# Value products of both head groups in one block on four quarters of TensorE, odd heads in a ring bank

## The diff under test

`attend` runs once a batch for both groups. It goes through pairs of head pairs `e`; for each query segment it issues four products: for both `s`, an even head pair (`o = 0`) to output partitions 0 to 63 and an odd one (`o = 1`) to 64 to 127. `s = 0` writes `bank_o`, `s = 1` a ring bank, a new turn `"o"` in `A_ORDER`. So the output has its heads in another order over the partitions, and the rows of the output weight are loaded in that order, in four transfers. `project` waits for the copy of `bank_o` before its first and for that of the ring bank before its third quarter. The orders of all engines' stages are new, and the stages behind `attend` run one iteration later for some batches (`project` at -4 and -3 where it was at -2 and -1). The diff, cut to its core (the new orders of GpSimd, ScalarE and VectorE are left out):

```diff
-        T_ORDER = [("p1", -2), ("x", 1), ("k0", 0), ("p0", -1), ("q0", 0), ("q1", 0), ("k1", 0), ("p1", -1),
-                   ("x", 2), ("q0", 1), ("k0", 1), ("p0", 0), ("q1", 1), ("n0", -2), ("n1", -2), ("k1", 1)]
-
-        A_ORDER = [("m0", -4), ("m1", -4), ("q1", 0), ("k1", 0), ("v1", 0), ("v0", 0), ("q0", 1), ("k0", 1),
-                   ("q1", 1), ("k1", 1), ("v0", 1), ("v1", 1), ("q0", 2), ("k0", 2)]
+        T_ORDER = [("p0", -2), ("q1", -1), ("k0", -1), ("k1", -1), ("p1", -2), ("q0", 0), ("x", 1), ("q1", 0),
+                   ("n0", -4), ("n1", -4), ("p0", -1), ("k1", 0), ("k0", 0), ("p1", -1), ("x", 2), ("q0", 1)]
+
+        A_ORDER = [("q0", 0), ("k0", 0), ("q1", 0), ("v0", -1), ("k1", 0), ("v1", -1), ("o", -2), ("v0", 0),
+                   ("v1", 0), ("q0", 1), ("k0", 1), ("m0", -4), ("m1", -4), ("q1", 1), ("k1", 1), ("o", -1)]
...
-                w = w_o[ds(layer, 1), :, :].rearrange("a (c p) n -> p (a c) n", p=P)
-                sp.dma_start(wo[:, :, :], w).then_inc(w_ol, 16)
+                w = w_o[ds(layer, 1), :, :].rearrange("a (e o s d) n -> o s d (a e) n", o=2, s=2, d=HD)
+                for o in range(2):
+                    for s in range(2):
+                        sp.dma_start(wo[HD * o:HD * o + HD, PG * s:PG * s + PG, :], w[o, s]).then_inc(w_ol, 16)
...
-                act.wait_ge(O_filled, 2 * (2 * q + d) + g + 1)
-                act.activation(oT[:, d % 2, PG * g:PG * (g + 1), :], bank_o[:, :].rearrange("p (a n) -> p a n", a=PG),
-                               ACT.Copy).then_inc(O_copied, 1)
+                b = AR.bank("o", q, d)
+                act.wait_ge(A_filled[b], AR.after("o", q, d))
+                ins = act.activation(oT[:, d % 2, PG * g:PG * (g + 1), :],
+                                     [bank_o, bank_a[b]][g][:, :].rearrange("p (a n) -> p a n", a=PG), ACT.Copy)
+                if g == 0:
+                    ins.then_inc(O_copied, 1)
+                else:
+                    ins.then_inc(A_read[b], 2)
...
-            def attend(q, d, g):
+            def attend(q, d):
+
+
                 par = d % 2
-                n = 2 * (2 * q + d) + g
-                due(pe, O_copied, n)
-                pe.wait_ge(T_copied[TR.bank(f"p{g}", q, d)], TR.after(f"p{g}", q, d))
-                if g == 0:
-                    pe.wait_ge(v_slotted[par], 64 * (q + d // 2) + 64)
+                b = AR.bank("o", q, d)
+                due(pe, O_copied, 2 * q + d)
+                due(pe, A_read[b], 2 * AR.before("o", q, d))
+                for bt, n in TR.latest(["p0", "p1"], q, d):
+                    pe.wait_ge(T_copied[bt], TR.after(n, q, d))
+                pe.wait_ge(v_slotted[par], 64 * (q + d // 2) + 64)
 
                 pe.matmul(bank_o[:, 0:1], ident_b[:, :], ident_b[:, 0:1], start=True, stop=True)
...
-                for p in range(PG):
-                    c = HD * (PG * g + p)
+                for e in range(G * PG // 2):
                     for i, (queries, _) in enumerate(SEGMENTS):
                         for s in range(2):
-                            r = slice(64 * s, 64 * s + 64)
-                            ins = pe.matmul(bank_o[r, P * p + queries.start:P * p + queries.stop], rows[s][i][:, c:c + HD],
-                                            pT[r, g, p, queries], start=True, stop=True)
-                ins.then_inc(O_filled, 1)
+                            for o in range(2):
+                                p = 2 * e + o
+                                ins = pe.matmul([bank_o, bank_a[b]][s][64 * o:64 * o + 64, P * e + queries.start:P * e + queries.stop],
+                                                rows[s][i][:, HD * p:HD * p + HD], pT[64 * s:64 * s + 64, p // PG, p % PG, queries],
+                                                start=True, stop=True)
+                ins.then_inc(A_filled[b], 1)
...
-                if k % 2 == 0:
-                    pe.wait_ge(O_copied, 2 * (2 * q + d) + k // 2 + 1)
+                if k == 0:
+                    pe.wait_ge(O_copied, 2 * q + d + 1)
+                if k == 2:
+                    pe.wait_ge(A_read[AR.bank("o", q, d)], 2 * AR.after("o", q, d))
```

More of the change, by code:

```diff
@@ L219, in gated_stack @@
         P_normed = sem("probs_normed")
-        O_filled = sem("o_filled")
         O_copied = sem("o_copied")
@@ L337, in gated_stack @@
         Q_FIRST, Q_LAST = -1, 50
-        Q_LOOP = (3, 46)
+        Q_LOOP = (3, 47)
         TR, AR = Ring(T_ORDER, XT_END), Ring(A_ORDER, 0)
@@ L422, in slot_v @@
                 par = d % 2
-                for b, name in AR.latest(["v0", "v1"], q, d):
-                    sp.wait_ge(A_read[b], 2 * AR.after(name, q, d))
+                b = AR.bank("v1", q, d)
+                sp.wait_ge(A_read[b], 2 * AR.after("v1", q, d))
                 for s in range(2):
@@ L544, in body @@
             def body(q):
-                if on(q, -4):
-                    add_bias(q - 2)
+                if on(q, -1):
+                    add_k(q, -1, 1)
+                if on(q, -1):
+                    rsqrt_k(q, -1, 1)
+                if on(q, -1):
+                    scale_k(q, -1, 1)
                 if on(q, -1):
@@ L562, in body @@
                     add_k(q, 0, 1)
+                if on(q, -4):
+                    ln_rsqrt(q - 2)
                 if on(q, 0):
@@ L572, in body @@
                     add_k(q, 1, 0)
+                if on(q, -4):
+                    add_bias(q - 2)
                 if on(q, 1):
@@ L580, in body @@
                     add_q(q, 1, 1)
[L581 to L588, removed]
             for q in range(Q_FIRST, Q_LOOP[0]):
@@ L770, in body @@
             def body(q):
[L771 to L778, removed]
+                if on(q, -2):
+                    softmax_exp(q, -2, 1, 1)
+                if on(q, -3):
+                    copy_o(q, -3, 0)
+                if on(q, -3):
+                    copy_o(q, -3, 1)
+                if on(q, -1):
+                    copy_k(q, -1, 0)
+                if on(q, -1):
+                    copy_q(q, -1, 1)
+                if on(q, 0):
+                    square(q, 0, 0, 0)
+                if on(q, -1):
+                    copy_k(q, -1, 1)
+                if on(q, 0):
+                    square(q, 0, 0, 1)
+                if on(q, 0):
+                    square(q, 0, 1, 0)
+                if on(q, -1):
+                    copy_v(q, -1, 0)
+                if on(q, 0):
+                    copy_q(q, 0, 0)
                 if on(q, -1):
@@ L781, in body @@
                 if on(q, 0):
-                    square(q, 0, 1, 0)
+                    square(q, 0, 1, 1)
                 if on(q, -1):
                     softmax_exp(q, -1, 0, 1)
-                if on(q, 0):
-                    square(q, 0, 1, 1)
+                if on(q, 1):
+                    copy_x(q, 1)
+                if on(q, -1):
+                    copy_v(q, -1, 1)
+                if on(q, -2):
+                    copy_o(q, -2, 0)
+                if on(q, -2):
+                    copy_o(q, -2, 1)
+                if on(q, 0):
+                    copy_q(q, 0, 1)
+                if on(q, 0):
+                    copy_v(q, 0, 0)
+                if on(q, -1):
+                    softmax_exp(q, -1, 1, 0)
+                if on(q, -4):
+                    copy_xn(q - 2)
+                if on(q, -1):
+                    softmax_exp(q, -1, 1, 1)
                 if on(q, 0):
@@ L789, in body @@
                 if on(q, 0):
+                    copy_k(q, 0, 1)
+                if on(q, 0):
                     copy_k(q, 0, 0)
[L791 to L804, removed]
+                if on(q, -4):
+                    gelu(q - 2, 2)
                 if on(q, 1):
@@ L808, in body @@
                     square(q, 1, 0, 1)
-                if on(q, -1):
-                    copy_o(q, -1, 0)
                 if on(q, 2):
                     copy_x(q, 2)
-                if on(q, -1):
-                    copy_o(q, -1, 1)
+                if on(q, -4):
+                    gelu(q - 2, 0)
+                if on(q, 1):
+                    copy_q(q, 1, 0)
+                if on(q, -4):
+                    gelu(q - 2, 1)
                 if on(q, 0):
                     softmax_exp(q, 0, 0, 0)
+                if on(q, 1):
+                    square(q, 1, 1, 0)
                 if on(q, 0):
@@ L819, in body @@
                 if on(q, 1):
-                    square(q, 1, 1, 0)
-                if on(q, 1):
                     square(q, 1, 1, 1)
[L823 to L826, removed]
                 if on(q, 0):
                     softmax_exp(q, 0, 1, 0)
[L829 to L846, removed]
             for q in range(Q_FIRST, Q_LOOP[0]):
@@ L1172, in add_mlp @@
                     for j in range(NG):
-                        if q == max(PAIRS - NP + NP // NG * (j + 1) - 1, 44):
+                        if q == max(PAIRS - NP + NP // NG * (j + 1) - 1, 45):
                             finish(j)
@@ L1182, in body @@
```

(162 more changed lines are left out.)

## What the kernel has to compute

```python
def local_attention(q, k, v):
    ...
    bk2, bv2 = (look(bk), look(bv))
    ...
    sim = jnp.einsum('bhwie,bhwje->bhwij', bq, bk2) * QK_SCALE
    sim = jnp.where(mask, -jnp.finfo(sim.dtype).max, sim)
    attn = jax.nn.softmax(sim, -1)
    out = jnp.einsum('bhwij,bhwje->bhwie', attn, bv2)
    return out.reshape(b, h, n, d)

def attn_layer(x, Wqkv, qs, ksc, Wo):
    ...
    out = local_attention(q, k, v)
    out = out.transpose(0, 2, 1, 3).reshape(b, n, INNER)
    return out @ Wo
    ...
for i in range(DEPTH):
    x = attn_layer(shift_tokens(x), Wqkv[i], q_scale[i], k_scale[i], Wo[i]) + x
    x = ffn_layer(shift_tokens(x), ln_g[i], ln_b[i], W1[i], b1[i], W2[i], b2[i]) + x
```

## The kernel as it stood

| | |
|---|---|
| time, median of 3 (us) | 2023.2 (2023.15 to 2024.15) |
| the profiled execution, time / span (us) | 2023.0 / 2021.2 |
| TensorE matmul busy | 1915.5 us, 95% |
| TensorE weight load busy | 1433.6 us, 71% |
| VectorE busy | 1573.1 us, 78% |
| ScalarE busy | 1538.4 us, 76% |
| GpSimd busy | 1449.7 us, 72% |
| granted TensorE clock, mean | 0.979 of full |
| value products (L1507) in the chain that ended last | 14% of the span |

### Profiler output for the unedited kernel

How to read it: one execution, slowest core, us unless ns; L and a number is a source line. 1 busy time by engine, 2 the same in 40 slices (tenths; PEclk the granted TensorE clock), 3 DMA queues, 4 the chain that set the end, 5 groups by cost and what they waited for, 6 DMA issues and landing times.

```text
span 2021.2 us, 71901 instructions
## 1 busy us (share of the span) xinstructions
PE 1915.5 (95%) x26260; PEld 1433.6 (71%) x26260; DVE 1573.1 (78%) x3205; ACT 1538.4 (76%) x5067; POOL 1449.7 (72%) x1094
## 2 busy tenths in 40 slices
PE   4886999999999999999999999999999999999996
PEld 3663777777777777777777777777777777777775
DVE  3885778878878878878778778778878778788883
ACT  2544788888788888878878878878878878878874
POOL 1004877878878778778778778778778778778781
PEclk9887999999999999999999999999999999999998
DMA  5000110112111011111011111011111011111011
GB/s 156 12 0 11 33 31 24 31 31 62 42 31 27 25 39 54 42 31 31 21 42 52 42 31 31 21 42 52 42 31 31 21 48 45 42 31 31 21 34 32
DMA packets 53457, 73.53 MB, mean 36 GB/s; under 512 B 9216, under 2 KB 22682, under 8 KB 53280
## 3 DMA queue, kind: packets, MB, share of 16 engines
q1 hardware_dynamic: 52236, 71.66, 12.9%
q10 hardware_dynamic: 1172, 1.21, 0.2%
HBM read 21.46 MB, written 1.05 MB: 11 GB/s over the span
## 4 chain that ended last, share of the span: by engine, by line
PE 64%; DVE 17%; issue 15%; ACT 2%; POOL 1%; DVEq 0%; ACTq 0%; POOLq 0%
PE bank L1450 15%; PE bank L1507 14%; PE bank L1431 10%; PE bank L1483 10%; PE bank L1546 6%; PE bank L1520 6%; DVE rope_u L1076 4%; DVE ss L1085 3%; DVE xn L1150 2%; PE bank L1475 2%; DVE rope_t L1074 2%; DVE probs L1116 2%; ACT sq L700 1%; DVE st L1135 1%; DVE pT L1109 1%
## 5 line engine op out<-in xcount | busy, mean ns | idle before, releaser
L727 ACT ACTIVATE probs<-bank,nb,rs 128x64 f32<-128x64 f32 x1536 | 604.6, 437 | 4.7 <-DVE nb L1102 4.1
L1450 PE MATMUL bank<-wqkv,xsT 128*128 128x512 f32 x1152 | 587.4, 612 | 19.3 <-ACT sq L700 13.2
L509 POOL TENSOR_TENSOR qr<-rope_t,rope_u 128x512 f32<-128x512 f32 x192 | 249.8, 1301 | 217.7 <-ACT sq L700 217.7
L1074 DVE TENSOR_TENSOR rope_t<-bank,tabs 128x512 f32<-128x512 f32 x384 | 263.0, 685 | 163.4 <-PE bank L1450 162.7
L727 ACT ACTIVATION_READ_ACCUMULATOR probs<-bank,nb,rs 128x1 f32 x1536 | 367.3, 239 | 0.0
L521 POOL TENSOR_TENSOR rs<-ss,neghalf 128x8 f32<-128x8 f32 x192 | 315.7, 1644 | 56.5 <-DVE ss L1088 51.0
L516 POOL TENSOR_TENSOR k<-rope_t,rope_u 128x512 f32<-128x512 f32 x192 | 280.8, 1463 | 65.1 <-ACT sq L700 65.1
L533 POOL TENSOR_TENSOR rs<-ss,neghalf 128x8 f32<-128x8 f32 x192 | 314.9, 1640 | 0.0
L700 ACT ACTIVATE sq<-bank 128x512 f32<-128x512 f32 x384 | 231.5, 604 | 101.5 <-DVE rope_u L1076 94.4
L1507 PE MATMUL bank<-pT,xp 64*64 64x64 f32 (+1 forms) x3072 | 306.5, 227 | 0.0
L1507 PE MATMUL bank<-pT,xpT 64*64 64x32 f32 (+1 forms) x6144 | 303.8, 217 | 0.0
(11 more groups left out here) (151 smaller groups left out, 3187.1 us busy)
## 6 DMA issues: line engine op xcount, KB each, us to landing
xpT<-xp SPq DMA_DIRECT2D x384, 128.0 KB, 2.4
wqkv<-in_L_ffn_Wqkv SPq DMA_DIRECT2D x36, 256.0 KB, 2.9
wo<-in_L_ffn_Wo SPq DMA_DIRECT2D x6, 512.0 KB, 3.6
ctx_g<-in_ctx SPq DMA_DIRECT2D x4, 512.0 KB, 3.9
w<-in_L_ffn_W SPq DMA_DIRECT2D x6, 341.0 KB, 2.9
mask_r<-in_mask_BxS_fk ACTq DMA_DIRECT2D x1, 1024.0 KB
out<-x SPq DMA_DIRECT2D x4, 256.0 KB, 2.8
w<-in_L_ffn_W SPq DMA_DIRECT2D x6, 128.0 KB
```

The costliest lines, as they stand in the source:

```text
L727: ins = act.activation(probs[:, g, p, s, :], bank_s[s][:, c:c + SLOTS], ACT.Exp, bias=nb[:, g, p, s:s + 1], scale=rs[:, par, g, 0, h:h + 1 ...
L1074: dve.tensor_tensor(tc_[:, w, :].rearrange("p (h d) -> p h d", d=HD), src.rearrange("p (h d) -> p h d", d=HD), tabs[:, 2 * w, ds(layer, 1) ...
L1450: pe.matmul(bank_a[b][:, :], xsT[:, d % 2, :], rhs, start=True, stop=True).then_inc(A_filled[b], 1)
```

## On the chip

Run time went up by 3.3%.

The changed kernel takes 2089.9 us (2089.17 to 2090.36), the kernel before in the same session 2023.7 us: a ratio of 1.0326, with a 95% interval of 1.0308 to 1.0343. It is 66 us slower, where 128 us less were forecast. The span of the profiled execution is 2087.2 us, against 2021.2 us.

A forecast was written before the change was run, and what follows sets the result against it. The prediction took TensorE to bound the part where the change acts: 2023 us, less 154 for faster value products, plus 26 for new waits (19) and drain (7), gives 1895 us, range 1862 to 1965 us.

The forecast's parts named there:

- four quarters double the rate of the value products: In TensorE's value products: 48 take what 24 took, one opening matmul goes; about 1.6 us less a batch, 154 us over 96.
- The side on which the forecast would have failed: In the value products: 64-column weight loads into quarters sharing rows run in sequence, no gain, about 2045 us; slower: chance 0.15.
- TensorE bounds a pair: In a steady pair of batches: TensorE busy 36.8 of 37.4 us, other engines about 30; the pair would shrink to 34.2 us.
- 0.4 us a pair for new waits: In each pair of batches: an allowance for new waits that take back part of the gain, 19 us in all.
- The transfers off the path: In the output weight load: its four pieces are off the path; no time was allowed for them.
- Drain and start: At the pipeline's end: the projection moves an iteration later and lengthens the drain, 7 us allowed.

## Review

### Why the prediction was wrong

The forecast was 1895 us, 128 us less; measured were 2090 us, 66 us more. The main cause of the slowdown is two stalls of TensorE at the start of each of the five later layers. They made ten of the 47 pairs (a pair is one iteration of the software pipeline, two batches) 45.1 us long instead of 37.3 us: 78 us. With SyncE's transfer list put in another order and nothing else touched, the changed kernel took 2014.2 us, 0.5% less than before. The second cause is that the usual pair shrank by 0.38 us where 2.8 were forecast, 2.4 us in each of 48 pairs, about 116 us. Together they are about 194 of the 195 us between forecast and measurement.

**That four quarters double the rate of the value products** was right. Two blocks of 1.62 us a batch became one of 1.63 us, 1.61 us less, as forecast (1.6). The side on which the forecast would have failed, weight loads of 64 columns that follow one another within the same rows, did not happen: with the same 48 products put on two quarters they took 2.85 us.

**That TensorE bounds a pair, so that 3.2 us less work comes back almost whole**, with 0.4 us a pair for new waits, is the step that failed. Of 3.22 us a pair, 0.38 us came out (37.69 to 37.31 us; the forecast read the pair as 37.4 us, the length of a window, which does not change its sum). The bound was read from TensorE's busy share and from the shortness of its waits, and neither says how far away the next bound is. The page before held a warning: TensorE was 95% busy, but only 64% of the chain that ended last, and VectorE 17%. The runs showed the next bound to be 0.4 us away in the new order and 0.8 us in the old:

- A chain through ScalarE's exponentials takes 1.5 us a pair. With half the exponentials left out (and the stalls gone) the changed kernel's pair fell to 35.80 us; with the products slowed to two quarters, the pair grew by 0.91 us for 2.44 us more work, which puts TensorE's own bound at about 35.78 us. How much of the 1.5 us is ScalarE's and how much VectorE's is open: one normalisation a pair on this chain took 1.72 us and, with half the exponentials out, 0.69 us.
- The other 1.3 us (34.47 us, that is 37.69 less 3.22, to 35.8) fit with two waits in the MLP part of the new order, 0.71 us for ScalarE's copy of the transposed layer norm output and 0.74 us for the gated product from VectorE. Both stand in the trace of every kernel run in the new order. With half the exponentials out they and 0.29 us of issue are all of TensorE's idle time in a pair, 1.74 us against 0.58 us before the change. No run took them out.
- The old order would not have let the gain through either. The kernel before, with half its value products left out, took 1983.6 us, 39 us less for 132.5 us less of TensorE's busy time, and waited for GpSimd and ScalarE in every pair, 1.0 and 0.8 us.

The Trainium skill, TensorEngine Tiling (Array Packing), PSUM Bottleneck, says that tiling speeds up TensorE but not the copies out of PSUM, which may then become the limit. The trace agrees in part. ScalarE went from 2% to 23% of the chain, but 12% are its exponentials, which read the scores' banks, and 1 or 2% each of the plain copies; the copies of the value products' own output are not among the lines shown of the chain.

**The transfers off the path.** The forecast looked at the four pieces of the output weight and called them off the path, and they are: no wait of TensorE names them. It did not look at what the new orders do to the other entries of the same list. The new order of TensorE's `body` shows both causes. `product_v(q, 0, 0)` now comes close behind `product_v(q, -1, 1)`, so the new layer's value weights, issued behind four transfers of the old layer's v, come too late (a wait of 6.4 us). And `mlp_out` stands next to `attend(q, -1)` at the end of the body, so the transfers of v that these products need are held up behind the load of the next MLP weight, which waits for `mlp_out` (5.6 us). Each wait made its pair 7.8 us longer, since the granted clock fell to half during it and the work behind it ran slower. Nothing was allowed for stalls, and they cost 78 us.

**Drain and start.** 7 us were allowed for a longer drain. The end after the last scores grew by 5.3 us and the first scores began 3.8 us later, 9 us in all: a term nearly right in size, though 3.8 us of it are at the start.

### What to carry to other kernels

Before a gain on the busiest engine is booked whole, ask what holds the kernel when that engine is faster: leaving half of its work out is a cheap run that answers it and needs only the old kernel (here 39 us came back of 132.5 us of busy time). The share of the busiest engine in the chain that ended last is a first hint (here 64%, at 95% busy). When stages move in a software pipeline, go through every in-order transfer list at the boundaries of the outer loop: an entry that waits for a stage now late holds up all entries behind it, and a product that moved close to the last user of its weights leaves no time to load the next ones. A page's averages hide such stalls; the slices and the distances from iteration to iteration show them.

### What the runs showed of the hardware

- 48 value products (f32, 64 weight columns, two quarters of the array in each half of its rows) took 1.63 us on four quarters, and 2.85 us when only two quarters in different rows worked at a time. The Trainium skill, TensorE: Matmul & The Clock Gate, The mechanism, says that weight loads overlap running matmuls only where the row groups differ; by that, quarters that share rows would have gained less, and here the measurement decides. The Trainium skill, TensorEngine Tiling (Array Packing), Key Properties, says that different tiles can load weights and multiply in parallel, and this agrees.
- An idle stretch of some 6 us cost more than itself: the granted clock fell to 0.50 in each of the two stalls and stayed there for some us of the work behind it, and each made its pair 7.8 us longer for a wait of 6.4 or 5.6 us. It also fell where no wait was longer than 1.4 us. With half the value products and half the exponentials left out of the old kernel, 14 pairs had a granted clock of 0.95 and took 37.7 us, and the usual ones with 1.00 took 36.1 us.
- VectorE's normalisation of 128x512 elements took 0.69 us, and 1.72 us where it began while GpSimd was at an addition of that size; in the kernel before, two of four a pair took 1.46 and 1.48 us, each begun while GpSimd was at an operation of 128x512 elements.
- Issuing one slot copy took SyncE 0.5 to 0.6 us, so four of them hold the list for 2.4 us before anything behind them is even issued.
